# A graph layer on one core: the first ten groups gathered from the raw rows of x, a ring of 16 groups, a shorter last group

## What was changed

- Block 0 of `src` (112 tiles of indices) is loaded first and turned first, and GpSimd gathers the first NX = 10 groups from the raw `x`. PE turns these rows and multiplies them by the source half of w1 in the loop.
- The ring of gathered rows has K = 16 slots; slots 8 to 15 lie in `x_all`, which is free once all node tiles are turned. The loop body is 16 steps. Windows and targets keep rings of KB = 8.
- The one-hots are made in the step of the first norm (group k-2) instead of that of the second (k-5), in a ring of 8.
- The last group has only two tiles, and all its operations are cut to them.
- The last three node tiles are multiplied into three banks, each with its own signal; VectorE scales the last of them.
- In the head, fills go from GpSimd to VectorE, the small vector loads from SyncE and GpSimd to ScalarE's queue, and the bases of the windows are worked out before `dst_table`.

```diff
-K = 8
+K = 16
+KB = 8
+HALF = 8
+NX = 10
...
+        a_more = x_all[:, 0:(K - KB) * T, :].rearrange("p (k t) c -> p k t c", t=T)
+        xg_T = x_all[:, (K - KB) * T:(K - KB) * T + 2 * T, :].rearrange("p (b t) c -> p b (t c)", b=2)
+        def rows_of(slot):
+            return a_src[:, slot, :, :] if slot < KB else a_more[:, slot - KB, :, :]
...
+        def filled(r, k, lag):
+            return tiles(K * r + k - lag) if isinstance(r, int) else T
...
+        def pe_source_turn(slot):
+            for t in range(T):
+                mm = nc.tensor.transpose(ps_t[0][:, t * P:(t + 1) * P], rows_of(slot)[:, t, :], ident[:])
+            return mm
+        def pe_source_product(bank, b):
+            for t in range(T):
+                nc.tensor.matmul(bank[:, t, :], xg_T[:, b, t * P:(t + 1) * P], mid[:, W1S, :], start=(t == 0),
+                                 stop=True, skip_group_check=True)
...
 # SyncE
+            sp.dma_start(src_t[:, 0, :], src[0:BT * P].rearrange("(p e) -> p e", e=P)).then_inc(src0_in, 16)
...
 # GpSimd
-            for q in range(NB):
-                pool.wait_ge(src_out[q], 16 * uses(q))
...
+            pool.wait_ge(early_out, 1)
+            for g in range(NX):
+                if g == KB:
+                    pool.wait_ge(node_T, NQ)
+                for t in range(T):
+                    at = g * T + t
+                    gather(rows_of(g)[:, t, :], x, src_idx[:, at:at + 1], gathered[g])
+            for q in range(NB):
+                pool.wait_ge(src_out[q], 16 * uses(q))
             def fast():
-                for g in range(G):
+                for g in range(NX, G):
                     k = g % K
                     if g >= K:
                         pool.wait_ge(c_ready[k % J], (g - K) // J + 1)
...
 # ScalarE, in the step
+                    if isinstance(r, int) and r * K + k < NX:
+                        act.wait_ge(x_turned, k + 1)
+                        if k >= 2:
+                            act.wait_ge(c_ready[(k - 2) % J], (k - 2) // J + 1)
+                        nc.scalar.copy(xg_T[:, k % 2, :], ps_t[0][:]).then_inc(x_copied, 1)
...
 # TensorE, head and step
+            nc.tensor.transpose(ps_cT[:, 0:BT], src_tf[:, 0, :], ident[0:BT, 0:BT]).then_inc(early_turned, 1)
...
+                        if isinstance(r, int) and r * K + k - 1 < NX:
+                            pe.wait_ge(x_copied, k)
+                            pe_source_product(ps_c[g.buf], (k - 1) % 2)
+                        else:
...
+                            pe_source_rows(ps_c[g.buf], g.slot, filled(r, k, 1))
...
 # TensorE, the last node tiles
-                    mm = nc.tensor.matmul(ps_l[:, j, :], acc[:, at:at + P], less_mean[:], start=True, stop=True)
-                mm.then_inc(fT_ready, 1)
+                    nc.tensor.matmul(ps_l[j][:, 0, :], acc[:, at:at + P], less_mean[:], start=True,
+                                     stop=True).then_inc(fT_ready, 1)
...
 # VectorE, in the step
-                    if norm2:
-                        if live(r, k, 6):
...
+                    if norm1:
+                        m2 = filled(r, k, 2)
+                        if live(r, k, 3):
+                            dve.wait_ge(seg_ready, r * K + (k - 2))
```

More of the change, by code:

```diff
@@ L52, in gnn_layer @@
     NW = (N + WIDE - 1) // WIDE
+    EARLY = 4 * NB * P - GW
     FT = E // P
@@ L59, in gnn_layer @@
     assert rest_e == 0 or own_e > 0
-    assert G > K
+    assert G > K and NX <= K and NX * T <= BT
     assert RE > 0 and (IB - 1) * BT < FT < NT
@@ L200, in gnn_layer @@
         v_in = sem("v_in")
+        src0_in = sem("src0_in")
         src_in = sem("src_in")
+        early_turned = sem("early_turned")
+        early_out = sem("early_out")
+        fill_ok = sem("fill_ok")
+        o_free = sem("o_free")
+        x_turned = sem("x_turned")
+        x_copied = sem("x_copied")
         dst_in = sem("dst_in")
@@ L299, in gnn_layer, with half, pair, first_pair @@
         LAST = (G + 6) // K
[L300 to L305, removed]
+        PAIRS = G // HALF - 1
+        LATE = 2 * PAIRS
+        assert 0 < NN - LATE <= 4 and R > 2 and K == 2 * HALF
+        def half(r, k):
+            return r * 2 + k // HALF
+        def pair(r, k, at):
+            return k % HALF == at and (not isinstance(r, int) or 2 <= half(r, k) < PAIRS + 2)
+        def first_pair(r, k):
+            return isinstance(r, int) and half(r, k) == 2
         def tiles(g):
             return min(T, (E + P - 1) // P - g * T)
+        def filled(r, k, lag):
+            return tiles(K * r + k - lag) if isinstance(r, int) else T
         def rounds(eng, step):
@@ L315, in rounds @@
             ahead = range(-B, B)
-            for r in range(3):
+            for r in range(2):
                 step(r, {q: r * B + q + 1 for q in ahead}, {0: r + 1, -1: r})
-            with eng.Fori(3, R) as r:
+            with eng.Fori(2, R) as r:
                 step(r, {q: eng.snap(r * B + (q + 1)) for q in ahead}, {0: eng.snap(r + 1), -1: r})
@@ L334, in both_paths, with act_sum_squares @@
                 general()
-        def act_sum_squares(which, junk_buf, bank, sums):
-            for t in range(T):
+        def act_sum_squares(which, junk_buf, bank, sums, m=T):
+            for t in range(m):
                 ins = nc.scalar.activation(junk[:, which, junk_buf, t, :], bank[:, t, :], ACT.Square,
@@ L346, in act_std, with act_high1, act_low2, pe_source_rows @@
                                         scale=1.0 / C)
-        def act_high1(b):
-            return nc.scalar.activation(aff[:, b, :], ps_cT[:], ACT.Identity, bias=be1_high[:, 0:1],
+        def act_high1(b, m=T):
+            return nc.scalar.activation(aff[:, b, 0:m * P], ps_cT[:, 0:m * P], ACT.Identity, bias=be1_high[:, 0:1],
                                         scale=g1_col[:, 0:1])
[L352 to L358, removed]
-            for t in range(T):
+        def act_low2(bank, m=T):
+            return nc.scalar.activation(u_low[:, 0:m, :], bank[:, 0:m, :], ACT.Copy, scale=SLOPE)
+        def pe_source_rows(bank, slot, m=T):
+            nc.tensor.matmul(bank[:, 0:m, :], ident[:], rows_of(slot)[:, 0:m, :], start=True, stop=True)
+        def pe_source_turn(slot):
+            for t in range(T):
+                mm = nc.tensor.transpose(ps_t[0][:, t * P:(t + 1) * P], rows_of(slot)[:, t, :], ident[:])
[4 more added lines that the diff above has]
+                                 stop=True, skip_group_check=True)
+        def pe_turn(b, m=T):
+            for t in range(m):
                 mm = nc.tensor.transpose(ps_cT[:, t * P:(t + 1) * P], cn[:, b, t, :], ident[:])
             return mm
-        def pe_second_product(b, bank):
-            nc.tensor.matmul(bank[:], ones_bf[:], b2_rows[:], start=True, stop=True)
-            for t in range(T):
+        def pe_second_product(b, bank, m=T):
+            nc.tensor.matmul(bank[:, 0:m, :], ones_bf[:], b2_rows[:, 0:m, :], start=True, stop=True)
+            for t in range(m):
                 mm = nc.tensor.matmul(bank[:, t, :], z[:, b, t * P:(t + 1) * P], mid[:, W2, :],
@@ L368, in pe_second_product, with dve_normalise, dve_leaky1, dve_scale_shift2 @@
             return mm
[L370 to L374, removed]
+        def dve_normalise(b, bank, rstds, m=T):
+            return nc.vector.tensor_tensor(cn[:, b, 0:m, :], bank[:, 0:m, :],
+                                           rstds[:, 0:m].unsqueeze(2).to_broadcast([P, m, C]), ALU.mult)
+        def dve_leaky1(b, m=T):
+            return nc.vector.scalar_tensor_tensor(z[:, b, 0:m * P], ps_cT[:, 0:m * P], g1_low[:, 0:1], aff[:, b, 0:m * P],
                                                   op0=ALU.mult, op1=ALU.max)
-        def dve_scale_shift2(bank, rstds):
-            for t in range(T):
+        def dve_scale_shift2(bank, rstds, m=T):
+            for t in range(m):
                 ins = nc.vector.scalar_tensor_tensor(bank[:, t, :], bank[:, t, :], rstds[:, t:t + 1], beta2_bc[:],
@@ L409, in _ @@
             sp.dma_start(x_all[0:NL, NN - 1, :], x[(NN - 1) * P:N]).then_inc(x_tail_in, 16)
-            for dest, dram, done in ((src_t, src, src_in), (dst_t, dst, dst_in), (ew_t, ew, ew_in)):
+            for dest, dram, done, b0 in ((src_t, src, src_in, 1), (dst_t, dst, dst_in, 0), (ew_t, ew, ew_in, 0)):
                 full = (IB - 1) * BT
-                sp.dma_start(dest[:, 0:IB - 1, :],
-                             dram[0:full * P].rearrange("(b p e) -> p b e", b=IB - 1, e=P)).then_inc(done, 16)
+                sp.dma_start(dest[:, b0:IB - 1, :],
+                             dram[b0 * BT * P:full * P].rearrange("(b p e) -> p b e", b=IB - 1 - b0,
+                                                                  e=P)).then_inc(done, 16)
                 sp.dma_start(dest[0:FT - full, IB - 1, :],
@@ L460, in step @@
                     k0 = 2 * h
+                    s0 = k0 % KB
                     if not live(r, k0, 0):
                         return
```

(182 more changed lines are left out.)

186 lines of the change are left out of this document (85 added, 101 removed).

## What the kernel has to compute

```python
source, target = src, dst
ef = concatenate([x[source], x[target]], axis=1)              # E x 256
h = leaky_relu(layer_norm(ef @ w1 + b1, g1, be1), 0.2)        # E x 128
h = leaky_relu(layer_norm(h @ w2 + b2, g2, be2), 0.2)
out = segment_sum(h * edge_weight[:, None], target, N)
return layer_norm_without_affine(x + out)
```

## Where the time went without the edit

| engine | busy us | share of span |
|---|---|---|
| TensorE (PE) | 792.6 | 75% |
| VectorE (DVE) | 888.7 | 84% |
| ScalarE (ACT) | 774.4 | 73% |
| GpSimd (POOL) | 749.9 | 71% |

### Profiler output for the unedited kernel

The page is one execution under the profiler, slowest core; times in us unless marked ns, Lnnn a source line. Parts: engine busy times, 40 slices in busy tenths (PEclk is TensorE's granted clock), DMA queues, the critical chain, the costliest instruction groups (busy, mean ns, idle before and its releaser), DMA issues.

```text
span 1063.5 us, 22610 instructions
## 1 busy us (share of the span) xinstructions
PE 792.6 (75%) x5574; PEld 632.1 (59%) x5674; DVE 888.7 (84%) x2439; ACT 774.4 (73%) x3877; POOL 749.9 (71%) x811
## 2 busy tenths in 40 slices
PE   4557887877787777777777877777877777877774
PEld 4545776665565655655655655655665665665563
DVE  4656999888888888888888888888888888888885
ACT  2437997777777777777777777777777777777783
POOL 2177777777777777777777777777777777777750
PEclk9878999999999999999999999999999999999997
DMA  7675333333333333333333333333333333333210
GB/s 191 174 212 144 91 91 93 91 87 89 90 82 91 90 84 91 88 86 91 89 83 93 88 84 91 89 84 92 85 86 93 83 88 92 80 91 93 66 48 14
DMA packets 96810, 100.20 MB, mean 94 GB/s; under 512 B 43662, under 2 KB 71819, under 8 KB 96728
## 3 DMA queue, kind: packets, MB, share of 16 engines
q0 software_dynamic: 25120, 51.50, 19.1%
q1 hardware_dynamic: 65328, 44.90, 15.3%
q10 hardware_dynamic: 6328, 3.42, 1.2%
HBM read 88.12 MB, written 11.63 MB: 94 GB/s over the span
## 4 chain that ended last, share of the span: by engine, by line
POOL 65%; issue 22%; DVE 4%; SPq 3%; PE 3%; ACT 2%; DMA 1%; POOLq 0%; ACTq 0%; DVEq 0%
POOL a_src L544 65%; SPq L407 1%; DVE ps_h L379 1%; ACT junk L339 1%; SPq L417 1%; PE ps_h L774 1%; DMA dst_table<-tab_dst 1%; DVE tab_rest L963 1%; DVE tab_dst L969 0%; DVE cn L371 0%; PE ps_c L774 0%; DMA src_table<-tab_src 0%; DVE z L374 0%; DVE y L384 0%; PE ps_c L356 0%
## 5 line engine op out<-in xcount | busy, mean ns | idle before, releaser
L544 POOL DMA_INDIRECT a_src<-src_table,src_idx x782 | 742.9, 950 | 279.3 <-issue 279.0
L356 PE MATMUL ps_c<-a_src,ident 128*128 128x512 f32 x392 | 218.7, 640 | 180.1 <-DMA a_src<-src_table,src_idx 172.8
L339 ACT ACTIVATE junk<-ps_c 128x128 bf16<-128x128 f32 x784 | 206.1, 277 | 185.8 <-PE ps_c L848 185.6
L339 ACT ACTIVATE junk<-ps_h 128x128 bf16<-128x128 f32 x784 | 210.0, 306 | 22.2 <-ACT fin L689 17.4
L379 DVE SCALAR_TENSOR_TENSOR ps_h<-ps_h,rstd,beta_bc 128x128 f32<-128x128 f32 x784 | 220.6, 349 | 0.1
L366 PE MATMUL ps_h<-mid,z 128*128 128x128 f32 x1568 | 210.0, 278 | 7.8 <-DVE y L384 1.5
L366 PEld LDWEIGHTS ps_h<-mid,z 128*128 128x128 f32 x1568 | 210.1, 195 | 5.8
L867 PE MATMUL ps_o<-seg,y 128*128 128x64 f32 x1568 | 198.2, 270 | 4.6 <-DVE y L384 4.6
L867 PEld LDWEIGHTS ps_o<-seg,y 128*128 128x128 f32 x1568 | 192.5, 193 | 4.8 <-DVE y L384 4.8
L356 PEld LDWEIGHTS ps_c<-a_src,ident 128*128 128x128 f32 x392 | 59.2, 190 | 215.8 <-issue 177.2
L339 ACT ACTIVATION_READ_ACCUMULATOR junk<-ps_h 128x1 f32 x784 | 186.1, 238 | 0.0
(11 more groups left out here) (150 smaller groups left out, 623.1 us busy)
## 6 DMA issues: line engine op xcount, KB each, us to landing
dst_bc<-dst_dram SPq DMA_DIRECT2D x98, 252.0 KB
a_src<-src_table,src_idx POOLq DMA_INDIRECT x782
win<-dst_table SPq DMA_DIRECT2D x196, 31.5 KB
dst_table<-tab_dst SPq DMA_DIRECT2D x12, 384.0 KB, 2.9
src_table<-tab_src SPq DMA_DIRECT2D x12, 256.0 KB, 3.4
out<-fin ACTq DMA_DIRECT2D x23, 128.0 KB, 1.9
x_all<-in_x SPq DMA_DIRECT2D x3, 768.0 KB, 11.2
x_all<-in_x SPq DMA_DIRECT2D x1, 512.0 KB, 8.6
```

The source lines that it names most:

```text
L339: ins = nc.scalar.activation(junk[:, which, junk_buf, t, :], bank[:, t, :], ACT.Square, accum_out=sums[:, t:t + 1])
L356: nc.tensor.matmul(bank[:], ident[:], a_src[:, slot, :, :], start=True, stop=True)
L544: nc.gpsimd.indirect_dma_start(out=dest, out_offset=None, in_=table, in_offset=bass.IndirectOffsetOnAxis(ap=index, axis=0)).then_inc(done, 16)
```

## Timing with the edit

Change in run time: -4.3%.

The changed kernel takes 1017.52 us (median of four runs, 1017.02 to 1018.11) against 1063.51 us before: a ratio of 0.9568, 95% interval 0.9556 to 0.958. The time lies inside the range of 1014 to 1035 us, 4.5 us under the forecast of 1022 us.

A forecast was written before the change was run, and what follows sets the result against it. The prediction took GpSimd's indirect gathers as the bound: 1063.8 - 41 (earlier start) + 5 (slower gathers, full ring) - 5 (tail) = 1023 us. It forecast 1022 us, with 1014 to 1035 holding it 8 times in 10.

The forecast's parts named there:

- GpSimd's stream of gathers: Whole kernel: 782 gathers, 5.0 us a group of four, about 978 us, stay the bound at an unchanged price.
- The start: Head: gathers of ten groups begin at 8 us instead of 48.9 us, so the stream starts 41 us earlier.
- slower gathers: Head: added gathers load DMA engines that are 60 to 70% busy; 2 us allowed.
- The ring did not run full: Head: 16 groups hold 80 us of gathers, 8 to 88 us, so GpSimd should just not run dry; 3 us allowed.
- The tail: After the last full group, 34.5 us remain; half-size last group and earlier one-hots save 5 us in all.
- The strongest way to the other side: Head: early gathers delay the first group some 45 us, GpSimd waits as long, about 1066 us; slower: 0.03.
- VectorE's busy time over 196 groups: Loop: VectorE, the busiest compute engine, has 888.7 us of work, at most 4.5 us a group, so compute keeps up.
- a loss of 5 us on the way: Sum: 2 us allowed for slower gathers and 3 us for a full ring.

## Looking back

### Why the prediction was right, and where its terms were off

**The main cause.** It was forecast that GpSimd's stream of gathers is the bound from end to end, so that a start 41 us earlier reaches the end. This held. The first gather went from 48.9 us to 4.9 us and the last from 1028.9 us to 984.2 us, with no change in the price of one (0.95 us and 0.30 us of issue). When GpSimd was made to wait again for the source table, with everything else as changed, the kernel took 1058.66 us instead of 1017.52 us. That one wait carries 41.1 us of the 46.0 us. The deep ring is needed beside it: with the early start and a lead of only 8 groups the kernel took 1044.36 us.

**The start was placed 3 us too late.** The sum took the first gather at 8 us, just after the time at which GpSimd finished its fills and ramps before (7.7 us). The fills had been moved to VectorE, and GpSimd was free at 3.7 us; it then waited 1.2 us for its indices and began at 4.9 us. So this term was 44.0 us and not 41.

**The early gathers were hardly slower.** The prediction allowed 2 us for slower gathers in the loaded head. A stretch of 10 us of the changed kernel, with busy time and count of TensorE, its weight loads, VectorE, ScalarE and GpSimd, then the granted clock, the DMA engines' busy share (0.95) and GB/s:

```profile
10.00:20.00 10.00, 8.88 (x60) 8.38 (x59) 9.72 (x32) 3.35 (x6) 7.55 (x8) 1.00 0.95 283
```

Eight gathers lie in those 10 us, at 0.94 us each, the price of the quiet middle of the kernel. The page "DMA: Bandwidth & Descriptors" of the Trainium skill, section "SWDGE vs HWDGE vs iDMA", says that GpSimd's cores compute the descriptors of such transfers in software; the trace agrees in so far as an issue took 0.94 us beside DMA engines that were 0.95 busy, and the same beside 0.37 in the loop. Four gathers between 53 and 79 us were slower, at 1.05 to 1.68 us, but so were five at the start of the kernel before, at 1.07 to 1.45 us; what held them up is not shown. The one added wait was 1.0 us at 46.1 us, for the tiles of x whose place the ring takes over (1.9 to 2.5 us in three more kernels measured with the early start). In all, the first 64 gathers took 82.8 us against 81.9 us before, and from the first gather to the last it was 0.6 us less than before.

**The ring did not run full.** 3 us were allowed for that. Group 16 needs the slot of group 0, whose first product began at 81.0 us and lasted 0.6 us, while GpSimd came to group 16 at 87.7 us: 6 us to spare, and more for every group after it. That the depth is needed was right: with a lead of 12 groups GpSimd stood 11.8 us and the kernel took 1029.79 us, with 8 it stood 26.1 us and the kernel took 1044.36 us.

**The tail was nearly right.** 5 us were forecast for the drain after the last full group; it went from 34.5 to 30.0 us. With the last group put back to full width the kernel took 1020.65 us, 3.1 us more, of which 2.6 us lie between the last group's product and the end. Counted from the last gather the drain is only 3.5 us shorter, because the last group's product came 5.1 us after that gather and not 4.2 us. An earlier group's products had been slow:

```profile
980.07 1.87 PE L387 MATMUL ps_c<-a_src,ident 128*128 128x512 f32 x2 [2.24 <-DMA a_src<-src_table,src_idx]
```

The same two products take 1.10 us near the end of the kernel before. TensorE had stood idle for 2.24 us here, and the granted clock of 980 to 984 us was 0.57, mostly the lower of its two levels (1.2 GHz). In three more kernels with the half group (the changed one with the late start, with a lead of 8 and with a lead of 12) these products took 1.10 us, and the last group's came 4.2 us after the last gather.

**The strongest way to the other side** was that the early gathers hold up the tables until the ring is full. The hold-up exists but is small: in the changed kernel with the gathers started late the first product came at 76.9 us, and at 78.4 to 81.0 us in the four profiles with the early ones. That is still earlier than the 83.2 us of the kernel before, and the 6 us to spare covered it. The time given for that case, 1066 us, was also somewhat high: without the allowance for a full ring its own terms give 1063.8 - 41 + 2 - 5 + 45 = 1064.8 us.

**A missing term that cost nothing.** The prediction took VectorE's busy time over 196 groups, 4.5 us, as the most that the compute engines need for a group, and so 0.5 us a group to spare below the 5.0 us of the gathers. Where the gathers were ahead the step itself was quicker than that: from the first product of group 48 to that of group 63, 15 steps on, it took 4.22 us.

```profile
285.86 0.63 PE L918 MATMUL ps_c<-win,pick 126*128 126x128 bf16 x4
...
349.12 0.39 PE L918 MATMUL ps_c<-win,pick 126*128 126x128 bf16 x4
```

But each return of the doubled loop to its head costs 7 to 8 us more than a step while the gathers are ahead (the next first product comes 11.7 us later, at 360.81 us), which the prediction put at nothing. Over a round of 16 steps that makes 4.7 us a group (ScalarE's timeline at 277.11 and 352.02 us, shown below). The compute engines caught up with the gathers only at about 700 us. In time, but with 0.3 us a group to spare and not 0.5 us.

**The terms together.** The sum had 41 us for the start, a loss of 5 us on the way and 5 us for the tail, a gain of 41 us. In the two traces these are 44.0, a gain of 0.6 and 3.5 us (from the last gather on), together 48.1 us, 7.1 us more. The profiled execution before was 1.5 us over the 1063.8 us that the sum starts from, and the changed kernel's 0.3 us under its median. Without these 1.8 us the gain is 46.3 us, which is 1063.8 less 1017.5 us. So the result lies 5.3 us under what the terms add up to, which is 1022.8 us (written as 1023, and forecast as 1022). The start and the allowances erred to the same side, and the tail a little to the other.

### What to carry to other kernels

When one engine's serial stream bounds the kernel from its first to its last instruction, what it waits for in the head is worth its full length at the end; look for work of that stream that needs none of the tables (here gathers from the raw input, paid for with cheap work on engines that have room). Then size the ring by time: the span from the new start to the first release, divided by the price of a group (here from 4.9 to 81.6 us, 76.7 us over 5.0 us, so 16), because each microsecond of a full ring gives one of the gain back. And take the pace of the other engines over whole rounds of the loop, returns included, in a stretch in which they are not fed slowly, and not from busy time over the count.

### What was not expected of the hardware

The loop body was doubled to 16 steps, and at each return to its head ScalarE now stands. ScalarE's timeline at three of them, 16 groups apart:

```profile
277.11 0.28 ACT L370 ACTIVATE junk<-ps_h 128x128 bf16<-128x128 f32 x1 [3.32 <-issue]
...
352.02 0.28 ACT L370 ACTIVATE junk<-ps_h 128x128 bf16<-128x128 f32 x1 [3.23 <-issue]
...
427.22 0.28 ACT L370 ACTIVATE junk<-ps_h 128x128 bf16<-128x128 f32 x1 [3.43 <-issue]
```

The gap shows in the other engines too. TensorE's first products come 11.75 us apart in the place of 3.9 to 4.2 us:

```profile
270.23 0.39 PE L918 MATMUL ps_c<-win,pick 126*128 126x128 bf16 x4
274.11 0.39 PE L918 MATMUL ps_c<-win,pick 126*128 126x128 bf16 x4
285.86 0.63 PE L918 MATMUL ps_c<-win,pick 126*128 126x128 bf16 x4
290.06 0.39 PE L918 MATMUL ps_c<-win,pick 126*128 126x128 bf16 x4
```

The next two fences are before, then after. Their first line is ScalarE's idle time put down to issue before its squares (us in all, times, longest), their second one instruction queue of the page (packets, MB, share).

```profile
ACT junk L339 <- issue: 4.0, 4, 1.1
...
q14 instruction: 22, 0.18, 0.1%
```

```profile
ACT junk L370 <- issue: 44.8, 19, 3.6
...
q14 instruction: 73, 0.60, 0.2%
```

There are nine such gaps, 9.7 to 12.3 us from one first product to the next, one at each of the nine returns of the loop. The queue that moves instructions carried 0.60 MB instead of 0.18 MB, so the body appears to be loaded anew each time. The page "Runtime: NRT & Kernel Launch" of the Trainium skill, section "Instruction fetch mechanics", says that a taken branch to code outside the window that an engine holds forces a fetch before execution can go on; these rows fit it, but no run here took the loop length apart, so this cause is argued and not shown. At about 7.6 us a return (11.75 less a usual step of some 4.2 us) it takes, as an estimate, about 68 us from the compute engines. None of it reached the end, since GpSimd's stream is unrolled and was the bound, and no such gap is in it: after group 16 it ran to 984.2 us with no wait for a slot, while the compute engines worked off the groups gathered ahead. If the gathers became cheaper, this would probably be the next thing to meet.
